# Routing spread over three blocks, queries between scores and values, weights split earlier, FFN blocks staggered

## The chip, the core and the metric

## The reference, cut to what matters

3327 tokens with 256 features (padded to 3328, 26 tiles of 128). A masked attention over a random graph, then a feed-forward layer with routing: each token picks 2 of 64 experts, an expert takes the first 256 picks in token order, and since all experts share W1 and W2 the layer is one dense FFN per token times a gate.

```python
q, k, v = xn @ Wq.T, xn @ Wk.T, xn @ Wv.T           # xn = layernorm(x)
scores = where(adj.T, q @ k.T, -1e30)
x = x + where(adj.T, softmax(scores), 0) @ v
h = layernorm(x)
probs, idx = top_k(softmax(h @ router_w.T), 2)      # two experts of 64 per token
pos = arange(N) - offsets[sorted_e]                 # rank of a pick in its expert
keep = pos < 256
y = gelu(h @ w1.T + b1) @ w2.T + b2                 # 256 -> 1024 -> 256
out = x + y * (sum of the kept probs)
```

## The kernel before, in words

**Precision.** Every large product is made of three matmuls, hi by hi, hi by lo and lo by hi, with 256 columns each. ACT makes the hi part by a copy or an exponential (L681, L746), and DVE (L838) or POOL (L411, L443, L446) subtracts it from the full value to get the lo part.

**Steps.** Attention goes by 13 blocks of 256 queries and 13 units of 256 keys, 169 steps in all. Step `s` is unit `u` of block `b`. The order on each engine is written out by hand in a function `step(s)` per engine; nothing schedules it. In a step PE makes the scores of `s` (12 matmuls, `scores`, L494) and the value products of `s-16` (12 matmuls, `values`, L523). Between them lie ACT's mask, DVE's mask addition (L872) and running maximum (L890), the subtraction of the block's maximum 14 steps after the scores (DVE L937, on POOL for 3 units of 13, L405), two exponentials on ACT (L746, L747) and the lo part on POOL (L411). `score_ps` has two buffers, `pT_hi` and `pT_lo` three, and the `ring` of masked scores 17 slots.

**Once a block.** At `u` = 0 and 1 PE turns the block's maximum (L512), DVE reduces and spreads it (L925, L929) and PE turns it back (L520). At `u` = 3 the value sums of block `b-2` are complete: DVE's `residual` (L944 to L949) takes them out of `attn_ps`, and PE's first value product of the next block waits for it (`attn_taken`), since it writes the same banks. Then come the second norm (`moments` on DVE, `second_norm` on POOL, `normalise` on ACT), the turn of the normalised tokens (L543), their hi and lo parts, and the router's logits on PE (L551, L553), which wait for the lo part. `queries(b+1)` (12 matmuls) stands at `u` = 5 behind the scores and ahead of the values.

**Routing.** Every third block from the fifth on, a batch of 6 token tiles is routed on DVE by a chain of instructions of 128x384 elements (L993 to L1052), at `u` = 2, 5, 7, 11 and 12 of one block: the best expert, the second best, then ranks. PE gives, for each tile, the count of earlier picks in the tile (`before` product, L563) and the tile's totals (`ones` product, L564), and DVE adds the totals up tile by tile (L1028). Batches 3 and 4 are routed during the FFN.

**The end.** After the last score the kernel has 16 more value products. ACT and POOL run the exponentials and lo parts of 13 of them, then split W2 and W1 into hi and lo (8 copies on ACT, 8 subtractions on POOL), then do the last of the exponentials. The FFN takes 13 blocks: `hidden(b)` (48 matmuls), gelu and split on ACT and DVE, `output(b)` (48 matmuls), `result(b)` on DVE (L1107, L1109). `output(b)` waits for `y_taken`, the reading of the former output by `result(b-1)`.

**Queues.** All loads and stores of this part are issued by SP in one written order with its own waits.

## Time and profile before

| | |
|---|---|
| median of 3 runs | 790.3 us (789.95 to 796.1) |
| profiled execution | 790.88 us, its span 789.1 us |
| PE busy | 719.2 us, 91% of the span, 5920 matmuls |
| DVE, ACT, POOL busy | 515.6, 407.9, 317.9 us |
| mean granted clock | 0.972 |

PE busy is near the span, so the time is read by what keeps PE idle and by the stretches at the lower clock. The page's slices show both at once:

```profile
PE   4999999999988889997988999798897589999998
PEclk8999999999999999999899999999999889999999
```

Each digit is a fortieth of the span, in tenths. The lower digits in the middle come three times, at even distance, and once more near slice 31.

### The profile page before, as it was taken

How to read it: one execution, taken by the hardware profiler on the slowest of the kernel's cores; microseconds unless marked ns; L12 is line 12 of the kernel's file. 1: busy time of each engine (PE TensorE's matmuls, PEld its weight loads, DVE VectorE, ACT ScalarE, POOL GpSimd, SP SyncE). 2: the span in 40 equal slices, each digit the busy share in tenths (PEclk: the TensorE clock that was granted, in tenths of full speed). 3: DMA queues.
4: the chain of work that ended last, by engine and by line, in shares of the span. 5: the costliest groups of instructions: out<-in, count | busy, mean ns of one | idle time of the engine just before them, and what ended most of it. 6: DMA issues, size and time to landing. Idle time of an engine off the chain costs nothing.

```text
span 789.1 us, 15276 instructions
## 1 busy us (share of the span) xinstructions
PE 719.2 (91%) x5920; PEld 709.2 (90%) x5920; DVE 515.6 (65%) x956; ACT 407.9 (52%) x774; POOL 317.9 (40%) x336
## 2 busy tenths in 40 slices
PE   4999999999988889997988999798897589999998
PEld 4999999999988889997988999798896479999998
DVE  4788576766677786767778676777865246654434
ACT  4554555555654455554454655354555545455543
POOL 5433545454643445453444545343557900000000
PEclk8999999999999999999899999999999889999999
DMA  9001011111110201111020111100032513122210
GB/s 289 35 2 57 9 50 42 57 42 57 42 44 28 71 15 42 57 41 44 28 71 15 59 39 41 44 28 28 15 121 94 186 51 110 42 81 81 79 56 28
DMA packets 27337, 45.81 MB, mean 58 GB/s; under 512 B 3457, under 2 KB 15361, under 8 KB 27265
## 3 DMA queue, kind: packets, MB, share of 16 engines
q1 hardware_dynamic: 26448, 44.25, 16.7%
q8 instruction: 46, 0.75, 0.4%
q10 hardware_dynamic: 816, 0.59, 0.2%
q14 instruction: 27, 0.21, 0.1%
HBM read 31.20 MB, written 13.63 MB: 57 GB/s over the span
## 4 chain that ended last, share of the span: by engine, by line
PE 61%; DVE 18%; issue 9%; ACT 5%; POOL 5%; DMA 1%; DVEq 0%; ACTq 0%; SPq 0%; POOLq 0%
PE score_ps L455 8%; PE score_ps L457 8%; PE score_ps L456 8%; PE attn_ps L533 7%; PE attn_ps L535 6%; PE attn_ps L534 6%; PE attn_ps L455 4%; PE attn_ps L457 3%; PE attn_ps L456 3%; DVE ring L937 2%; DVE ring L872 2%; POOL pT_lo L411 2%; ACT ring L747 2%; DVE max_ps L890 2%; PE route_ps L551 1%
## 5 line engine op out<-in xcount | busy, mean ns | idle before, releaser
L411 POOL TENSOR_TENSOR pT_lo<-ring,pT_hi 128x512 fp32r<-128x512 f32 x169 | 219.7, 1302 | 276.2 <-ACT ring L747 269.7
L746 ACT ACTIVATE pT_hi<-ring 128x512 fp32r<-128x512 f32 x169 | 106.2, 628 | 242.5 <-DVE ring L937 163.9
L533 PE MATMUL attn_ps<-v_hi,pT_hi 128*128 128x258 f32 x676 | 200.8, 297 | 31.8 <-DVE x L949 19.3
L455 PE MATMUL score_ps<-qT_hi,xnT_hi 128*128 128x256 f32 x780 | 220.0, 282 | 0.0
L456 PE MATMUL score_ps<-qT_lo,xnT_hi 128*128 128x256 f32 x780 | 218.5, 280 | 0.0
L457 PE MATMUL score_ps<-qT_hi,xnT_lo 128*128 128x256 f32 x780 | 218.1, 280 | 0.0
L872 DVE TENSOR_TENSOR ring<-score_ps,no_edge 128x512 f32<-128x512 f32 x169 | 116.5, 689 | 125.5 <-PE score_ps L457 107.8
L535 PE MATMUL attn_ps<-v_hi,pT_lo 128*128 128x258 f32 x676 | 194.5, 288 | 0.0
L534 PE MATMUL attn_ps<-v_lo,pT_hi 128*128 128x256 f32 x676 | 194.2, 287 | 0.0
L533 PEld LDWEIGHTS attn_ps<-v_hi,pT_hi 128*128 128x128 f32 x676 | 130.7, 193 | 35.4 <-issue 20.0
L455 PEld LDWEIGHTS score_ps<-qT_hi,xnT_hi 128*128 128x128 f32 x780 | 149.5, 192 | 0.0
L456 PEld LDWEIGHTS score_ps<-qT_lo,xnT_hi 128*128 128x128 f32 x780 | 149.0, 191 | 0.0
L457 PEld LDWEIGHTS score_ps<-qT_hi,xnT_lo 128*128 128x128 f32 x780 | 148.7, 191 | 0.0
L534 PEld LDWEIGHTS attn_ps<-v_lo,pT_hi 128*128 128x128 f32 x676 | 131.8, 195 | 0.0
L535 PEld LDWEIGHTS attn_ps<-v_hi,pT_lo 128*128 128x128 f32 x676 | 131.5, 195 | 0.0
L747 ACT ACTIVATE ring<-ring 128x512 f32<-128x512 f32 x169 | 104.0, 615 | 0.0
L709 ACT ACTIVATE no_edge<-edges_sb 128x512 bf16<-128x512 uint8 x156 | 95.9, 614 | 6.3 <-DVE ring L872 6.3
L890 DVE TENSOR_TENSOR max_ps<-ring,max_ps 128x512 f32<-128x512 f32 x130 | 89.9, 692 | 1.6
L937 DVE TENSOR_TENSOR ring<-ring,shift_ps 128x512 f32<-128x512 f32 x130 | 87.7, 678 | 0.5 <-PE shift_ps L520 0.5
L838 DVE TENSOR_TENSOR v_lo<-ring,v_hi 128x512 fp32r<-128x512 f32 x52 | 34.7, 690 | 46.5 <-ACT v_hi L681 46.5
L455 PE MATMUL attn_ps<-xnT_hi,v_hi 128*128 128x256 f32 x208 | 58.9, 283 | 3.4 <-issue 2.8
L456 PE MATMUL attn_ps<-xnT_lo,v_hi 128*128 128x256 f32 x208 | 58.4, 281 | 0.0
(144 smaller groups left out, 1053.5 us busy)
## 6 DMA issues: line engine op xcount, KB each, us to landing
edges_sb<-in_edges SPq DMA_DIRECT2D x13, 832.0 KB, 4.5
x<-in_x SPq DMA_DIRECT2D x13, 256.0 KB, 2.7
x_out<-x SPq DMA_DIRECT2D x13, 256.0 KB, 2.0
xhatT_out<-rT_hi SPq DMA_DIRECT2D x13, 256.0 KB, 2.1
xhatT_out<-rT_lo SPq DMA_DIRECT2D x13, 256.0 KB, 2.5
qT_hi<-xhatT_out SPq DMA_DIRECT2D x13, 256.0 KB, 2.7
qT_lo<-xhatT_out SPq DMA_DIRECT2D x13, 256.0 KB, 3.0
ring<-x_out SPq DMA_DIRECT2D x13, 256.0 KB, 4.6
```

What stands on the lines that cost most here:

```text
L411: g.tensor_tensor(pT_lo[:, h % 3], slot(h), pT_hi[:, h % 3], ALU.subtract).then_inc(probs_split, 1)
L455: pe.matmul(out_ps, lhs[0], rhs[0], start=start, stop=False)
L456: pe.matmul(out_ps, lhs[0], rhs[1], start=False, stop=False)
L457: return pe.matmul(out_ps, lhs[1], rhs[0], start=False, stop=stop)
L533: pe.matmul(attn_ps[t][:, 0:VW], hi, v_tiles[0][:, m], start=(m == 0), stop=False)
L534: pe.matmul(attn_ps[t][:, 0:D], hi, v_tiles[1][:, m, 0:D], start=False, stop=False)
L535: mm = pe.matmul(attn_ps[t][:, 0:VW], lo, v_tiles[0][:, m], start=False, stop=(m == TILES - 1))
L746: a.activation(pT_hi[:, h % 3], slot(h), ACT.Exp).then_inc(exp_hi_out, 1)
L747: a.activation(slot(h), slot(h), ACT.Exp).then_inc(exp_out, 1)
L872: v.tensor_tensor(slot(s), score_ps[s % 2][:], no_edge[:, s % 2], ALU.add).then_inc(masked, 1)
L890: v.tensor_tensor(max_ps[:], slot(s), so_far, ALU.max).then_inc(max_seq, 1)
L937: v.tensor_tensor(two, two, shift_ps[:, 0:B].unsqueeze(1).to_broadcast([P, 2, B]), ALU.subtract) \
```

## The change

Five edits.

1. Routing of a batch is written as 16 small functions, called one per step over three blocks (`route(i, at, u)`). `at` is the block within the batch, and the calls stand at `u` = 1, 6, 7, 8, 10 and 11. The ranks are summed by PE: `ranks(i)` now makes 12 matmuls in `route_ps` where it made 2, and stands at `u` = 0 of the third block. DVE's six additions of totals become one.
2. `queries(b+1)` moves from `u` = 5 to `u` = 3, between the scores and the values there; its hi and lo parts follow at `u` = 3 and 4. The norm, turn and logits of block `b-2` move one to two steps later.
3. W1 is loaded in four pieces, three during the last block of scores, and ACT and POOL split them in steps `u` = 9 to 12 of that block. ACT splits W2 in the steps after it. POOL splits W2 behind its last lo part. The 3 subtractions of POOL in the last value block move to DVE.
4. The loads of SP are reordered accordingly, and `load_xhatT` runs further ahead.
5. In the FFN, PE makes `hidden(b+1)` ahead of `output(b)`, and DVE makes `result(b-1)` behind `hidden_lo` of block `b`.

```diff
-        w1nat = edges_sb[:, 0:KC * F * 4].bitcast(F32).rearrange("p (k f) -> p k f", k=KC)
+        w1_at = [TILES * B + p * KC * B * 4 for p in range(FP - 1)] + [0]
+        w1nat = [edges_sb[:, at:at + KC * B * 4].bitcast(F32).rearrange("p (k f) -> p k f", k=KC) for at in w1_at]
...
         def batch_in(b):
 
             i, at = divmod(b - PAIRS - 2, PAIRS)
-            return i if at == 0 and i >= 0 else None
+            return (i, at) if i >= 0 and b <= BLOCKS else (None, None)
+
+        def pool_shifts(c):
+            return POOL_SHIFTS if c < BLOCKS - 1 else ()
+
+        def shifts_by_dve(h):
+
+            c, u = divmod(h, UNITS)
+            return DVE_SHIFTS * c + u + 1 - sum(i <= u for i in pool_shifts(c))
...
+            def load_w1(p):
+                sp.wait_ge(masks, ALL - UNITS if p == FP - 1 else ALL - 2 * UNITS)
+                sp.dma_start(w1nat[p], w1T_in[:, p * B:(p + 1) * B].rearrange("(k p) f -> p k f", p=P)).then_inc(w1_in[p], 16)
+
+            def load_w2(p):
+                sp.wait_ge(probs_split, FREE[p] - RING + 1)
                 sp.dma_start(pair_slot[p], w2T_in[2 * p * P:(2 * p + 2) * P].rearrange("(f p) d -> p f d", p=P)) \
-                    .then_inc(w2_in, 16)
-            load_xhatT(1)
-            store_x1(BLOCKS - 2)
-            store_xhatT(BLOCKS - 2)
+                    .then_inc(w2_in[p], 16)
...
+            load_xhatT(0)
+            for p in range(FP):
+                load_w1(p)
+            for p in range(FP):
+                load_w2(p)
+            load_xhatT(1)
+            for b in range(3):
                 load_final(b)
+            store_x1(BLOCKS - 2)
+            for b in range(3, 9):
+                load_final(b)
+            store_xhatT(BLOCKS - 2)
+            for b in range(9, BLOCKS - 1):
+                load_final(b)
+            load_xhatT(2)
...
+                if u == 6 and b >= 2:
+                    second_norm(b - 2)
                 ahead = s - SHIFT_AT + 1
-                if 0 <= ahead < ALL and ahead % UNITS in POOL_SHIFTS:
+                if 0 <= ahead < ALL and ahead % UNITS in pool_shifts(ahead // UNITS):
                     shift(ahead)
                 if 0 <= s - SHIFT_AT < ALL:
                     probs_lo(s - SHIFT_AT)
-                if u == 4 and b >= 2:
-                    second_norm(b - 2)
-
-            for s in range(UNITS, ALL + UNITS):
...
+            for s in range(UNITS, ALL + SHIFT_AT):
                 step(s)
-
+            w1_lo(FP - 1)
             for p in range(FP):
                 pool.wait_ge(w2_hi_out, p + 1)
                 pair = slice(2 * p, 2 * p + 2)
                 g.tensor_tensor(w2T[1][:, pair], pair_slot[p], w2T[0][:, pair], ALU.subtract).then_inc(w2_split, 1)
-                pool.wait_ge(w1_hi_out, p + 1)
-                pair = slice(p * B, (p + 1) * B)
-                g.tensor_tensor(w1T[1][:, :, pair], w1nat[:, :, pair], w1T[0][:, :, pair], ALU.subtract) \
-                    .then_inc(w1_split, 1)
-            for s in range(ALL + UNITS, ALL + SHIFT_AT):
-                step(s)
-            second_norm(BLOCKS - 1)
+                if p == 0:
+                    second_norm(BLOCKS - 1)
...
+                pe.wait_ge(logits_taken, min(PAIRS * i + PAIRS + 2, BLOCKS))
+                flat = picked[:].rearrange("p t e -> p (t e)")
+                pe.matmul(route_ps[:, 0:n * E], before[:], flat[:, 0:n * E], start=True, stop=False)
+                for j in range(1, n):
+                    pe.matmul(route_ps[:, j * E:n * E], ones[:], flat[:, 0:(n - j) * E], start=False, stop=(j == n - 1))
+                for j in range(n):
+                    mm = pe.matmul(route_ps[:, ROUTE * E:(ROUTE + 1) * E], ones[:], flat[:, j * E:(j + 1) * E],
+                                   start=(j == 0), stop=(j == n - 1))
+                mm.then_inc(ranks_ready, 1)
...
-                if u == 5 and b + 1 < BLOCKS:
+                if u == 3 and b + 1 < BLOCKS:
                     queries(b + 1)
-                if u == 7 and b >= 2:
+                if u == 8 and b >= 2:
                     turn_xhat(b - 2)
-                if u == 9 and b >= 2:
+                if u == 11 and b >= 2:
                     logits(b - 2)
-                if u == 11 and batch_in(b) is not None:
-                    ranks(batch_in(b))
+                i, at = batch_in(b)
+                if u == 0 and i is not None and at == 2:
+                    ranks(i)
...
+            hidden(0)
+            for b in range(BLOCKS - 1):
+                hidden(b + 1)
                 if b == 0:
                     turn_xhat(BLOCKS - 1)
                 if b == 1:
                     logits(BLOCKS - 1)
-                if b == 2:
+                if b == 4:
                     ranks(last - 1)
-                if b == 5:
+                if b == 8:
                     ranks(last)
-                if b < BLOCKS - 1:
-                    output(b)
-                else:
-                    last_output(b)
+                output(b)
+            last_output(BLOCKS - 1)
...
-                if u == 5 and b >= 2:
+                if u == 3 and b + 1 < BLOCKS:
+                    queries_hi(b + 1)
+                if u == 6 and b >= 2:
                     normalise(b - 2)
-                if u == 6 and b + 1 < BLOCKS:
-                    queries_hi(b + 1)
-                if u == 8 and b >= 2:
+                if u == 9 and b >= 2:
                     router_hi(b - 2)
-                if u == 7 and batch_in(b) is not None:
-                    router_exps(batch_in(b))
-
-            for s in range(UNITS, ALL + UNITS):
-                step(s)
+                i, at = batch_in(b)
+                if u == 7 and i is not None and at == 0:
+                    router_exps(i)
+                if b == BLOCKS - 1 and UNITS - FP <= u < UNITS - 1:
+                    w1_hi(u - (UNITS - FP))
+                if b == BLOCKS and u == 2:
+                    w1_hi(FP - 1)
+                if b == BLOCKS and u in (4, 6, 8, 10):
+                    w2_hi(u // 2 - 2)
 
             def w2_hi(p):
-                act.wait_ge(w2_in, 16 * FP)
+                act.wait_ge(w2_in[p], 16)
                 copy(w2T[0][:, 2 * p:2 * p + 2], pair_slot[p]).then_inc(w2_hi_out, 1)
 
             def w1_hi(p):
-                act.wait_ge(w1_in, 16)
-                copy(w1T[0][:, :, p * B:(p + 1) * B], w1nat[:, :, p * B:(p + 1) * B]).then_inc(w1_hi_out, 1)
-
-            act.wait_ge(scores_ready, ALL)
-            for p in range(FP):
-                w2_hi(p)
-                w1_hi(p)
-            for s in range(ALL + UNITS, ALL + SHIFT_AT):
+                act.wait_ge(w1_in[p], 16)
+                act.wait_ge(scores_ready, ALL - UNITS + F // P)
...
-            normalise(BLOCKS - 1)
...
+            def gate_ranks(i):
+                n = batch_size(i)
                 dve.wait_ge(ranks_ready, i + 1)
-                for j in range(ROUTE):
-                    dve.wait_ge(gate_seq, 2 + GATE_STEPS * i + j)
-                    if j < n:
-                        v.tensor_tensor(queue[:, j + 1], queue[:, j], q_ps[:, j * E:(j + 1) * E], ALU.add) \
-                            .then_inc(gate_seq, 1)
-                    else:
-                        dve.sem_inc(gate_seq, 1)
+                gated(i, 0)
+                v.tensor_tensor(cand[:, 0:n], route_ps[:, 0:n * E].rearrange("p (t e) -> p t e", t=n),
+                                queue[:].unsqueeze(1).to_broadcast([P, n, E]), ALU.add).then_inc(gate_seq, 1)
+                gated(i, 1)
+                v.tensor_tensor(queue[:], route_ps[:, ROUTE * E:(ROUTE + 1) * E], queue[:], ALU.add) \
+                    .then_inc(ranks_taken, 1)
...
+            def route(i, at, u):
+                if at == 0:
+                    if u == 1:
+                        route_best(i)
+                    if u == 6:
+                        route_shift(i)
+                    if u == 7:
+                        route_ties(i)
+                    if u == 8:
+                        route_order(i)
+                    if u == 10:
+                        route_first(i)
+                    if u == 11:
+                        route_rest(i)
+                if at == 1:
+                    if u == 1:
+                        route_ties2(i)
+                    if u == 6:
+                        route_order2(i)
+                    if u == 7:
+                        route_second(i)
+                    if u == 8:
+                        route_picks(i)
+                if at == 2:
+                    if u == 1:
+                        gate_ranks(i)
+                    if u == 6:
+                        gate_kept(i)
+                    if u == 7:
+                        gate_weigh(i)
+                    if u == 8:
+                        gate_sums(i)
+                    if u == 10:
+                        gate_inverse(i)
+                    if u == 11:
+                        gate(i)
...
-                if u == 2:
+                if u == 2 and b < BLOCKS:
                     copy_shift(b - 1)
-                if u == 4 and c >= 0:
+                if u == 4 and b + 1 < BLOCKS:
+                    queries_lo(b + 1)
+                if u == 5 and c >= 0:
                     moments(c)
-                if u == 6 and b + 1 < BLOCKS:
-                    queries_lo(b + 1)
-                if u == 8 and c >= 0:
+                if u == 9 and c >= 0:
                     router_lo(c)
-                if u == 10 and c >= 0:
+                if u == 12 and c >= 0:
                     take_logits(c)
+                i, at = batch_in(b)
                 if i is not None:
-                    if u == 2:
-                        route_shift(i)
-                        route_first(i)
-                    if u == 5:
-                        route_rest(i)
-                    if u == 7:
-                        route_second(i)
-                    if u == 11:
-                        gate_queue(i)
-                    if u == 12:
-                        gate(i)
+                    route(i, at, u)
...
+                if b > 0:
+                    result(b - 1)
+            result(BLOCKS - 1)
```

How the order moves, first on DVE. This is block 5, `u` = 2 and 3, before; `sums` to `x` is `residual`, on which PE's next value product waits.

```order
L876 COPY shift_sb<-shift_ps 128x256 [waits pool_shifted]
L993 TENSOR_REDUCE best<-logits_sb 128x6 [waits logits_taken]
L994 TENSOR_TENSOR router_exp<-logits_sb,best 128x384 [waits route_seq]
L1000 TENSOR_TENSOR cand<-logits_sb,best 128x384
L1001 TENSOR_TENSOR cand<-cand,rev 128x384 [waits route_seq]
L1002 TENSOR_REDUCE best<-cand 128x6 [waits route_seq]
L1003 TENSOR_TENSOR first<-rev,best 128x384 [waits route_seq]
L944 TENSOR_SCALAR sums<-attn_ps 128x2 [waits x1_in1,values_done,route_seq]
L946 RECIPROCAL inv_sum<-sums 128x2 [waits finish_seq]
L949 SCALAR_TENSOR_TENSOR x<-attn_ps,inv_sum,x 128x256 [waits finish_seq]
L949 SCALAR_TENSOR_TENSOR x<-attn_ps,inv_sum,x 128x256
```

The same place in the changed program, from the end of `u` = 1:

```order
L1026 TENSOR_REDUCE best<-logits_sb 128x6 [waits logits_taken]
L903 TENSOR_TENSOR ring<-score_ps,no_edge 128x512 [waits scores_ready,probs_split,masks]
L968 TENSOR_TENSOR ring<-ring,shift_ps 128x512
L921 TENSOR_TENSOR max_ps<-ring,max_ps 128x512 [waits max_seq,masked]
L907 COPY shift_sb<-shift_ps 128x256 [waits pool_shifted]
L975 TENSOR_SCALAR sums<-attn_ps 128x2 [waits x1_in1,values_done]
L977 RECIPROCAL inv_sum<-sums 128x2 [waits finish_seq]
L980 SCALAR_TENSOR_TENSOR x<-attn_ps,inv_sum,x 128x256 [waits finish_seq]
L980 SCALAR_TENSOR_TENSOR x<-attn_ps,inv_sum,x 128x256
```

Of the six routing instructions ahead of `sums` none is left there; the one that remains (`best`) stands a step earlier.

On PE, block 2, `u` = 3, where the scores end and the values of the next block begin; before:

```order
L456 MATMUL score_ps<-qT_lo,xnT_hi 128x256
L457 MATMUL score_ps<-qT_hi,xnT_lo 128x256
L533 MATMUL attn_ps<-v_hi,pT_hi 128x258 [waits attn_taken,probs_split]
L534 MATMUL attn_ps<-v_lo,pT_hi 128x256
L535 MATMUL attn_ps<-v_hi,pT_lo 128x258
```

and with the change, where the 12 matmuls of the queries begin behind the same score:

```order
L479 MATMUL score_ps<-qT_lo,xnT_hi 128x256
L480 MATMUL score_ps<-qT_hi,xnT_lo 128x256
L478 MATMUL q_ps<-xnT_hi,a_hi 128x256 [waits q_split]
L479 MATMUL q_ps<-xnT_lo,a_hi 128x256
L480 MATMUL q_ps<-xnT_hi,a_lo 128x256
...
L480 MATMUL q_ps<-xnT_hi,a_lo 128x256
L556 MATMUL attn_ps<-v_hi,pT_hi 128x258 [waits attn_taken,probs_split]
L557 MATMUL attn_ps<-v_lo,pT_hi 128x256
L558 MATMUL attn_ps<-v_hi,pT_lo 128x258
```

The wait for `attn_taken` now stands behind 12 matmuls more.

On ACT near the last value products, `xnT_hi` is the hi part of W1 or W2; before:

```order
L746 ACTIVATE pT_hi<-ring 128x512 [waits values_done,shifted]
L747 ACTIVATE ring<-ring 128x512
L681 ACTIVATE xnT_hi<-ring 128x512 [waits w2_in,scores_ready]
L681 ACTIVATE xnT_hi<-edges_sb 128x2x256 [waits w1_in]
L681 ACTIVATE xnT_hi<-ring 128x512 [waits w2_in]
L681 ACTIVATE xnT_hi<-edges_sb 128x2x256 [waits w1_in]
L681 ACTIVATE xnT_hi<-ring 128x512 [waits w2_in]
L681 ACTIVATE xnT_hi<-edges_sb 128x2x256 [waits w1_in]
L681 ACTIVATE xnT_hi<-ring 128x512 [waits w2_in]
L681 ACTIVATE xnT_hi<-edges_sb 128x2x256 [waits w1_in]
L746 ACTIVATE pT_hi<-ring 128x512 [waits values_done,shifted]
L747 ACTIVATE ring<-ring 128x512
```

and with the change, in the steps `u` = 3 to 6 of block 13:

```order
L775 ACTIVATE pT_hi<-ring 128x512 [waits values_done,shifted]
L776 ACTIVATE ring<-ring 128x512
L711 ACTIVATE xnT_hi<-ring 128x512 [waits w2_in0]
L775 ACTIVATE pT_hi<-ring 128x512 [waits values_done,shifted]
L776 ACTIVATE ring<-ring 128x512
L775 ACTIVATE pT_hi<-ring 128x512 [waits values_done,shifted]
L776 ACTIVATE ring<-ring 128x512
L782 ACTIVATE xhat<-x,shift,rstd 128x256 [waits xhat_turned,norm2_ready]
L782 ACTIVATE xhat<-x,shift,rstd 128x256
L711 ACTIVATE xnT_hi<-ring 128x512 [waits w2_in1]
```

The eight copies in a row are gone from ahead of the last pair of exponentials; single copies stand between pairs of exponentials, and so does `normalise` (`xhat`).

## Rows read from the trace of the kernel before

**Rows 1.** The page: the span.

```profile
span 789.1 us, 15276 instructions
```

**Rows 2.** Waits on PE: total us, times, longest us.

```profile
PE attn_ps L533 <- DVE x L949: 19.3, 12, 4.8
PE route_ps L551 <- DVE rT_lo L838: 10.3, 6, 2.7
PE shift_ps L520 <- DVE max_cols L929: 6.9, 4, 2.1
```

**Rows 3.** Windows: stretch, length, busy PE, PEld, DVE, ACT, POOL, clock, DMA, GB/s.

```profile
288.95:330.07 41.12, 40.53 (x342) 40.16 (x343) 28.55 (x52) 23.46 (x43) 21.38 (x19) 1.00 0.13 47
234.72:288.49 53.77, 44.13 (x345) 43.49 (x344) 42.50 (x80) 23.88 (x45) 21.86 (x19) 0.94 0.11 37
370.73:424.85 54.12, 44.51 (x344) 43.88 (x344) 42.49 (x80) 23.88 (x45) 21.87 (x19) 0.91 0.10 36
507.06:561.26 54.20, 44.57 (x344) 43.95 (x344) 42.49 (x80) 23.87 (x45) 21.86 (x19) 0.91 0.06 21
```

**Rows 4.** Timeline of PE: start, duration, instruction, [idle before <-releaser].

```profile
239.56 0.36 PE L533 MATMUL attn_ps<-v_hi,pT_hi 128*128 128x258 f32 x1 [4.83 <-DVE x L949]
...
288.95 0.36 PE L533 MATMUL attn_ps<-v_hi,pT_hi 128*128 128x258 f32 x1 [0.46 <-DVE x L949]
```

**Rows 5.** Timeline of DVE, then POOL, at the first of these waits.

```profile
234.75 1.51 DVE L994 TENSOR_TENSOR router_exp<-logits_sb,best 128x384 f32<-128x384 f32 x1
236.18 0.55 DVE L1000 TENSOR_TENSOR cand<-logits_sb,best 128x384 f32<-128x384 f32 x1
...
234.59 1.26 POOL L411 TENSOR_TENSOR pT_lo<-ring,pT_hi 128x512 fp32r<-128x512 f32 x1 [1.78 <-ACT ring L747]
```

**Rows 6.** Window, one stretch at the lower clock.

```profile
625.60:635.80 10.20, 3.49 (x16) 3.49 (x17) 0.44 (x3) 0.00 (x0) 6.65 (x6) 0.50 0.01 2
```

**Rows 7.** Timeline of PE, the first product of value block 0.

```profile
72.29 0.39 PE L533 MATMUL attn_ps<-v_hi,pT_hi 128*128 128x258 f32 x1 [1.02 <-POOL pT_lo L411]
```

**Rows 8.** Timeline of PE, rank products, then router products 64 columns wide.

```profile
270.95 0.34 PE L563 MATMUL route_ps<-picked,before 128*128 128x384 bf16 x1
271.12 0.33 PE L564 MATMUL q_ps<-picked,ones 128*128 128x384 bf16 x1
...
131.46 0.24 PE L553 MATMUL route_ps<-rwT,rT_lo 128*128 128x64 f32 x1
131.54 0.30 PE L551 MATMUL route_ps<-rwT,rT_hi 128*128 128x128 f32 x1
```

**Rows 9.** Windows from the last score to the FFN, and the steady FFN.

```profile
590.10:641.50 51.40, 35.26 (x262) 32.99 (x262) 18.76 (x39) 25.43 (x46) 34.47 (x30) 0.90 0.34 115
660.00:785.90 125.90, 125.35 (x1079) 124.89 (x1077) 61.41 (x132) 62.69 (x135) 0.00 (x0) 1.00 0.19 62
```

**Rows 10.** Timeline of PE, waits between the last score and the FFN.

```profile
598.78 0.36 PE L533 MATMUL attn_ps<-v_hi,pT_hi 128*128 128x258 f32 x1 [1.06 <-DVE x L949]
...
632.31 0.58 PE L533 MATMUL attn_ps<-v_hi,pT_hi 128*128 128x258 f32 x1 [8.96 <-POOL pT_lo L411]
...
644.31 0.36 PE L455 MATMUL attn_ps<-xnT_hi,v_hi 128*128 128x256 f32 x1 [2.82 <-issue]
```

**Rows 11.** Timeline of ACT, then POOL, around the split of the weights.

```profile
618.38 0.63 ACT L746 ACTIVATE pT_hi<-ring 128x512 fp32r<-128x512 f32 x1
...
619.43 0.62 ACT L681 ACTIVATE xnT_hi<-ring 128x512 fp32r<-128x512 f32 x1
...
631.00 1.25 POOL L411 TENSOR_TENSOR pT_lo<-ring,pT_hi 128x512 fp32r<-128x512 f32 x1
```

**Rows 12.** Timeline of DVE late in the FFN.

```profile
779.01 0.69 DVE L838 TENSOR_TENSOR v_lo<-ring,v_hi 128x512 fp32r<-128x512 f32 x1 [2.26 <-ACT v_hi L681]
...
774.95 0.42 DVE L1107 TENSOR_TENSOR block_max<-attn_ps,b_sb 128x256 f32<-128x256 f32 x1 [3.04 <-PE attn_ps L457]
775.41 0.48 DVE L1109 SCALAR_TENSOR_TENSOR ring<-block_max,gates,ring 128x256 f32<-128x256 f32 x1
```

200 lines of the change are left out of this document (125 added, 75 removed).

## The prediction, made before the changed kernel ran

> **What bounds the kernel.** I read the page's span and PE's share, then who makes PE wait, then windows by block, then the timeline around the waits. PE is the bound: in a plain block of queries it is busy 40.53 of 41.12 us [rows 3], in the steady FFN 125.35 of 125.9 us [rows 9]. So the time falls only by idle PE, by the lower clock, or by less PE work. The waits say where PE idles: on DVE's `residual` (19.3 us), on the router's lo part (10.3) and on the spread maximum (6.9) [rows 2]. These are not spread evenly. The three blocks with a routing batch take 53.77, 54.12 and 54.20 us where a plain one takes 41.12, with the same work on PE, and DVE is busy 42.5 us in each against 28.55 [rows 3]. The timeline gives the cause: PE waits 4.83 us on `residual` [rows 4], and just before DVE was in the routing chain, whose `router_exp` instruction began at 234.75 [rows 5]. The other two waits of such a block are the longest of their lines, 2.7 and 2.1 us [rows 2]. The clock falls with them: 1.00 in the plain block, 0.94 and 0.91 in the three [rows 3].
>
> **Routing in single steps.** Per batch DVE's chain ahead of `residual` disappears, and so do those ahead of the router's lo part and the maximum. The most a step now gets is two instructions of 0.55 us [rows 5], beside 28.55 / 13 = 2.2 us of its other work in a step of 41.12 / 13 = 3.16 us. The routing itself is 42.5 - 28.55 = 14 us of DVE; spread over three blocks it gives 28.55 + 14 / 3 = 33.2 us of work in a block of about 40.7, so it fits on average, and a delay inside a step is covered: `score_ps` has two buffers, so a mask may come a step late, and a shift stands two steps ahead of its product. The block should fall to the length of the plain one: 53.77 + 54.12 + 54.20 - 3 x 41.12 = **-38.7 us**. This takes the lost clock with it. For what is left I bound: nothing, or one instruction that runs 1.0 us longer (1.51 against 0.55 us for the same shape, [rows 5]) and shows in full once in each of the nine blocks that now carry routing, 9 us. I take **+1.5**, near the lower end, since DVE still has 7 us idle a block.
>
> **Queries between scores and values.** In plain blocks PE waits 0.46 us on `residual` [rows 4]. The 12 matmuls of `queries` now stand ahead of that wait: the steady FFN's 1079 matmuls in 125.9 us [rows 9] give 0.117 each, 1.4 us. That covers 0.46, in the seven plain and three routed blocks from 2 to 11 (blocks 12 and 13 make no queries), and the 1.02 us at value block 0 as well [rows 7]: 10 x 0.46 + 1.02 = **-5.6 us**. What is queued behind it: ACT's `queries_hi` waits for PE inside `u` = 3 with the next mask behind it, about 1.4 us later than its exponentials; the exponential of the next step has two steps to its product, so I cost it at nothing. If that cover were gone it would cost up to 1.4 us a block.
>
> **The rank products.** PE made two products of 384 columns, 0.17 us each [rows 8], 0.34. Now it makes one of 384, five that fall from 320 to 64 columns, and six of 64. The first six have 1344 columns, at 0.17 / 384 per column 0.60 us; a product with 64 columns takes 0.08 us of PE [rows 8], six of them 0.48. That is 1.08, or 0.75 more, in four batches, and about 0.1 in the last: **+3.1 us**. Bounds: all 1728 columns at the column's price, +1.7; each small product as dear as one of 256 columns (0.117), +4.4. At `u` = 0 the ranks also wait for `take_logits` of the step before, which DVE does right behind the maximum that PE waits for anyway; it hides behind `turn_max`.
>
> **From the last score to the FFN.** PE is busy 35.26 of 51.40 us there, 16.1 idle [rows 9], and 2.82 more ahead of the first output [rows 10]. The largest part is one wait of 8.96 us on POOL [rows 10], which worked through the eight weight subtractions before its last lo part. It brought a stretch of 10.2 us at half clock with PE busy for 3.49 [rows 6], so 1.7 us were lost. In all 18.9 + 1.7 = 20.6 us. The change takes away the eight copies and subtractions from ahead of the last exponential; W1 goes into the last block of scores, where POOL is busy only about 21 of 41 us [rows 3]; `hidden(1)` fills the 2.82. What remains: 1.06 us on `residual` in block 13, where no scores and no queries cover it [rows 10]. Between, PE needs 12 x 0.117 = 1.40 us a step, ACT 1.05 for its pair of exponentials (618.38 to 619.43), POOL 1.25 [rows 11]. But with three `pT` buffers these run in a ring: 1.40 + 1.05 + 1.25 and some 0.1 for each of four hand-overs (my estimate) is 4.1 us for three steps, 1.37 each against PE's 1.40. So nothing is spare, and what ACT and POOL do in between reaches PE in part: five weight copies of 0.52 [rows 11], `normalise` and `router_hi` as three more (1.6), `second_norm` at under one lo part (1), in all 5.2 us, and at most 8 with the exchange of lo part and shift at `u` = 9, where DVE and ACT wait for each other. I take 4.6. Left are 1.06 + 4.6 = 5.7 us: **-14.9 us**. The bounds are 1.06 and 9 us left, -19.5 and -11.6. After the last lo part POOL still splits W2, with `second_norm` between, which must wait for DVE's `residual` and `moments`; each gelu waits for its piece, while PE has `hidden(0)` and `hidden(1)`, 11.2 us, to do. That cover is thin only for `normalise` and the turn behind `hidden(1)`.
>
> **The FFN.** PE was full, so the stagger gains nothing inside. It costs at the end: `last_output` needs `y_taken` of `result(11)`, which DVE now does behind `hidden_lo(12, 3)`, and that needs ACT's copy, which waits for the end of `output(11)`. A copy of 0.52 [rows 11], a subtraction of 0.69 [rows 12], then add, multiply-add, add: 0.42, 0.48, 0.42 [rows 12]: **+2.5 us**. In the other blocks the same chain lies beside the 5.6 us of `hidden`. Routing of batch 3 at FFN block 5 adds eight instructions to it, the six large ones at 0.55 us, and may show 1 us of it; I leave that in the range.
>
> **Sum.** -38.7 + 1.5 - 5.6 + 3.1 - 14.9 + 2.5 = -52.1. Against the profiled execution, 790.9 us (span 789.1 and 1.8 around it, [rows 1]), this is 738.8; that execution lies 0.6 us above the median of the runs shown, which I leave in the rounding: **739 us**.
>
> **Rivals.**
> 1. *The routing instructions meet POOL.* `router_exp` took 1.51 us and the next one of the same shape 0.55; POOL's L411 ran from 234.59 to 235.85, and the long one ended 0.41 after it [rows 5]. So an instruction of DVE that starts beside one of POOL waits it out. Before, a chain of five paid this once; alone in its step each may pay it, some twelve a batch, 12 x 1.0 us more on DVE over three blocks, 4 a block, and POOL may be held in turn. Against: 33.2 + 4 is still below 40.7. If it shows as 1 us in each of nine blocks, 739 + 9 - 1.5 gives 747 us. Chance 0.12. The Trainium skill's page "SBUF — State Buffer", section "SBUF: two separate sides", states this as a rule: VectorE with two inputs in SBUF and a GpSimd instruction that reads SBUF share a port pair as an exclusive lock, and the later one is blocked until the first is through. By this rule, the 0.41 us behind POOL's end agrees.
> 2. *The ring of the last values runs slower, or a weight comes late.* ACT works in order, so a copy of W2 that waits for its load holds the exponentials. For: the ring has no slack. Against: the loads are issued some steps ahead. Then a wait like the 8.96 us comes back, with its clock: 739 + 9 + 1.7 gives 750 us. Chance 0.09.
> 3. *It doesn't do what it says.* The waits on `residual`, lo part and maximum come back in other steps, since DVE's work is the same: half of 38.7 stays, 758 us. Against: DVE idles 12.6 us in a plain block [rows 3]. Chance 0.03.
> 4. *Slower: the staggered FFN is bound by ACT and DVE.* A gelu now stands on ACT behind a hi copy that waits for the former `output`, and the next `hidden` waits for that gelu. If this ring doesn't close within PE's 11.2 us a block, the work of ACT, 62.69 us in 125.9 [rows 9] or 5.5 a block, lies bare: 12 x 5.5 = 66, 805 us. It decides the sign from 52 / 12 = 4.3 us a block on. Against: the last gelu of a block ends about 4 us into `output`, and its reader starts at 5.6 + 4.2. Chance 0.02.
>
> **How the numbers follow.** My forecast gets 0.74. With the better bounds (1.5, 1.4 and 4.6 less) the sum is 731, the low end; the high end, 753, takes in rivals 1 and 2 with 3 us for their own spread. Rivals 3 and 4 and what lies under 731 are left out. About 1%, 8 us, can be told from no change here. All cases but rival 4 are faster by more than that: faster 0.97, slower 0.02, and 0.01 for a mixture of losses that ends within 8 us.
>
> **What would show it.** Windows of all blocks from 2 to 11 should be 40.7 us long, 41.4 where the ranks stand, at clock 1.00. No wait of PE on `residual` in them, one of about 1 us in block 13. The timeline should show no wait of PE above 2 us between the last score and the FFN, and none in the FFN but about 2.5 us ahead of the last output. Wrong would be: routing blocks that stay above 42 us, a lower clock past the start, or an ACT that waits for the load of W2.

## The result

The changed kernel takes 735.38 us (median of 4 runs, 734.87 to 735.74) against 791.42 us for the kernel before (median of 4, 789.95 to 796.1). The ratio is 0.9282, 95% interval 0.9241 to 0.9323. The forecast was 739 us, 731 to 753. The profiled execution took 735.74 us, its span 734.0, 55.1 us less than [rows 1]; the sum had said 52.1. So the kernel gained 3 us more than the sum had said, and two parts of the sum missed by more than that, in opposite directions.

The page of the changed kernel, span, busy time and granted clock:

```profile
span 734.0 us, 15337 instructions
...
PE 708.3 (97%) x5962; PEld 702.6 (96%) x5962; DVE 495.9 (68%) x932; ACT 408.9 (56%) x774; POOL 315.3 (43%) x333
...
PEclk9999999999999999999999999999989999999999
```

PE now fills 97% of the span. The stretches at the lower clock in the three routed blocks, which had pulled their mean to 0.94, 0.91 and 0.91 [rows 3], are gone, and one notch of the line is left, in block 12. The waits of PE (us in total, times, longest us) answer to [rows 2]:

```profile
PE attn_ps L556 <- POOL pT_lo L432: 5.8, 4, 4.4
PE attn_ps L478 <- DVE block_max L1208: 2.7, 1, 2.7
...
PE attn_ps L556 <- DVE x L980: 1.5, 2, 1.1
...
PE route_ps L567 <- ACT xhat L782: 0.7, 1, 0.7
```

The 19.3 us on `residual` have become 1.5, in blocks 12 and 13. The waits on the router's lo part and on the spread maximum have no line. The wait of 8.96 us on POOL [rows 10] is gone too, but two waits are new: 4.4 us on POOL in one piece, in block 12, and 2.7 us on the reading of an output. Windows of the changed kernel (stretch, length, busy PE, PEld, DVE, ACT, POOL, clock, DMA share, GB/s), from one turn of the maximum to the next as far as 546.20, then to the FFN, then the FFN to PE's end:

```profile
220.23:260.29 40.06, 40.06 (x345) 40.06 (x344) 31.97 (x59) 23.78 (x45) 21.57 (x19) 1.00 0.14 49
300.35:341.25 40.90, 40.90 (x357) 40.77 (x356) 30.92 (x59) 23.36 (x44) 21.50 (x19) 1.00 0.14 48
...
502.33:546.20 43.87, 38.99 (x320) 38.63 (x319) 30.50 (x55) 23.71 (x44) 22.97 (x20) 0.96 0.21 67
546.20:578.40 32.20, 28.98 (x223) 27.32 (x223) 18.80 (x38) 19.95 (x37) 25.04 (x21) 0.95 0.54 164
578.40:730.80 152.40, 149.66 (x1278) 148.90 (x1276) 74.24 (x154) 78.56 (x163) 5.17 (x6) 0.99 0.20 67
```

The first is a block with routing instructions, the second one with the rank products: PE is never idle in either. Cut at the same places, turns of the maximum and the first `hidden`, the two traces compare so:

| stretch | before | after | change | forecast |
|---|---|---|---|---|
| start to the first turn | 66.3 | 65.6 | -0.7 | 0 |
| blocks 1 to 11 | 483.5 | 436.8 | -46.7 | -39.2 |
| block 12 | 41.0 | 43.9 | +2.9 | -2.1 |
| to the first `hidden` | 44.3 | 32.2 | -12.1 | -11.4 |
| FFN, to PE's last matmul | 150.9 | 152.4 | +1.5 | +0.5 |

(The forecast column deals out the terms of the sum: the maximum's wait of the third routed block, 2.1, falls into block 12, the 2.8 us ahead of the first output into the FFN, and two, one and two of the five rank products into the second, fourth and fifth row.) The second row gained 7.5 us more than forecast, the third lost 5.0.

### The profile page after: what moved, and what is told of

It reads as the page before. It is cut to its first block, busy times and chain, and to the rows that moved or that the text cites. A ratio compares the mean times of both kernels' runs of the same rounds, so it can differ in the third digit from the quotient of the medians.

```text
span 734.0 us, 15337 instructions
## 1 busy us (share of the span) xinstructions
PE 708.3 (97%) x5962; PEld 702.6 (96%) x5962; DVE 495.9 (68%) x932; ACT 408.9 (56%) x774; POOL 315.3 (43%) x333
## 4 chain that ended last, share of the span: by engine, by line
PE 87%; issue 4%; DVE 3%; POOL 3%; ACT 2%; DMA 1%; SPq 0%; DVEq 0%; POOLq 0%; ACTq 0%
PE score_ps L478 11%; PE score_ps L480 11%; PE score_ps L479 11%; PE attn_ps L556 10%; PE attn_ps L558 10%; PE attn_ps L557 10%; PE attn_ps L478 4%; PE attn_ps L479 4%; PE attn_ps L480 4%; POOL pT_lo L432 1%; PE max_ps L535 1%; DMA ring<-in_x 1%; PE q_ps L480 1%; PE q_ps L479 1%; PE q_ps L478 1%
## 5 line engine op out<-in xcount | busy, mean ns | idle before, releaser
L556 PE MATMUL attn_ps<-v_hi,pT_hi 128*128 128x258 f32 x676 | 197.0, 291 | 7.4 <-POOL pT_lo L432 5.8
L557 PE MATMUL attn_ps<-v_lo,pT_hi 128*128 128x256 f32 x676 | 191.3, 283 | 0.0
L558 PE MATMUL attn_ps<-v_hi,pT_lo 128*128 128x258 f32 x676 | 191.2, 283 | 0.0
L478 PEld LDWEIGHTS score_ps<-qT_hi,xnT_hi 128*128 128x128 f32 x780 | 147.0, 188 | 0.0
L479 PEld LDWEIGHTS score_ps<-qT_lo,xnT_hi 128*128 128x128 f32 x780 | 146.7, 188 | 0.0
L556 PEld LDWEIGHTS attn_ps<-v_hi,pT_hi 128*128 128x128 f32 x676 | 128.3, 190 | 8.8 <-POOL pT_lo L432 8.2
L557 PEld LDWEIGHTS attn_ps<-v_lo,pT_hi 128*128 128x128 f32 x676 | 129.1, 191 | 0.0
L558 PEld LDWEIGHTS attn_ps<-v_hi,pT_lo 128*128 128x128 f32 x676 | 128.6, 190 | 0.0
L968 DVE TENSOR_TENSOR ring<-ring,shift_ps 128x512 f32<-128x512 f32 x133 | 89.9, 677 | 1.8 <-PE shift_ps L543 1.8
L711 ACT ACTIVATE v_hi<-ring 128x512 fp32r<-128x512 f32 x52 | 32.8, 632 | 49.6 <-PE attn_ps L480 48.3
```

The source lines that it names most:

```text
L478: pe.matmul(out_ps, lhs[0], rhs[0], start=start, stop=False)
L479: pe.matmul(out_ps, lhs[0], rhs[1], start=False, stop=False)
L556: pe.matmul(attn_ps[t][:, 0:VW], hi, v_tiles[0][:, m], start=(m == 0), stop=False)
L557: pe.matmul(attn_ps[t][:, 0:D], hi, v_tiles[1][:, m, 0:D], start=False, stop=False)
L558: mm = pe.matmul(attn_ps[t][:, 0:VW], lo, v_tiles[0][:, m], start=False, stop=(m == TILES - 1))
```

## Experiments

Times are medians of 4 runs; kernels measured together share their runs of the kernel before (791.87 us for the first four, 790.86 for the next four, 790.97 for the last two).

### Block 12: who held the exponentials

The timeline of the changed kernel around the wait of 4.42 us, SP, then ACT, POOL and PE:

```profile
533.72 0.32 SPq L304 DMA_DIRECT2D xhatT_out<-rT_hi  x1
...
535.55 7.94 SPq L332 DMA_DIRECT2D edges_sb<-in_w1T  x4
...
532.39 0.58 ACT L711 ACTIVATE rT_hi<-route_ps 128x512 fp32r<-128x512 f32 x1
539.87 0.63 ACT L711 ACTIVATE xnT_hi<-edges_sb 128x512 fp32r<-128x512 f32 x1 [6.91 <-DMA edges_sb<-in_w1T]
...
542.14 1.27 POOL L432 TENSOR_TENSOR pT_lo<-ring,pT_hi 128x512 fp32r<-128x512 f32 x1 [7.03 <-ACT ring L776]
...
543.46 0.58 PE L556 MATMUL attn_ps<-v_hi,pT_hi 128*128 128x258 f32 x1 [4.42 <-POOL pT_lo L432]
```

PE's line names POOL, but POOL had itself been idle for 7.03 us behind ACT. The one that stood still is ACT, for 6.91 us, at its first W1 copy. The load had been free to go since the masks of block 11, but SP issues in order, and ahead of it stands the store of the router's tokens of block 10 (533.72), which waits for `router_lo` at `u` = 9 of block 12, the same step in which ACT wants W1. The first experiment issues these loads ahead of that store.

```diff
+                if b == BLOCKS - 1:
+                    for p in range(FP - 1):
+                        load_w1(p)
                 load_residual(b)
                 if b >= 2:
                     store_xhatT(b - 2)
...
             load_xhatT(0)
-            for p in range(FP):
-                load_w1(p)
+            load_w1(FP - 1)
```

> The changed kernel with the three early W1 loads issued by SP at the start of block 12, ahead of the load of the residual and the store of the router's transposed tokens, behind which they stand now. Theory (SP's order): in the changed kernel the first W1 load is issued at 535.55, after the store that waits for block 12's router_lo; ACT reaches its W1 copy and waits 6.91 us for the landing, and PE stands idle 4.42 us with a stretch at half clock behind it. Early loads take both away: block 12 falls from 43.88 to about 38.3 us, the kernel by 5.5 to 8 us, to 727.5 to 730 us. Rival A (POOL): the wait is made by POOL's W1 subtractions, which stand between lo parts in u = 10 to 12; then it stays, 735 us. Rival B: the wait moves to the next late thing, the W2 loads, at less than its size: 731 to 733.

Measured: 728.84 us (728.15 to 730.47), ratio 0.921 (0.9192 to 0.9227), 6.5 us less than the changed kernel. In its trace SP issues the three loads at 512.32:

```profile
512.32 1.72 SPq L308 DMA_DIRECT2D edges_sb<-in_w1T  x3
```

The windows of block 12, then of the stretch to the first `hidden`:

```profile
501.91:540.71 38.80, 37.69 (x321) 37.32 (x319) 30.21 (x55) 23.31 (x44) 23.84 (x20) 1.00 0.24 76
540.71:572.28 31.57, 27.68 (x223) 26.13 (x223) 19.21 (x39) 20.48 (x39) 24.20 (x21) 1.00 0.55 167
```

Block 12 falls from 43.87 to 38.80 us and its clock rises from 0.96 to 1.00. SP's order was the cause; POOL's subtractions are still there, and rival A is out. Block 12 and the stretch behind it give 5.7 us of the gain. In the profiled executions another 1.5 us lie in the FFN, which this edit doesn't touch: there the clock stayed up at the last output, as the next section shows.

### The end: waiting for the former output to be read

ACT, DVE and PE of the changed kernel at the last output:

```profile
720.80 0.63 ACT L711 ACTIVATE v_hi<-ring 128x512 fp32r<-128x512 f32 x1 [0.78 <-PE attn_ps L480]
...
721.46 0.69 DVE L869 TENSOR_TENSOR v_lo<-ring,v_hi 128x512 fp32r<-128x512 f32 x1 [0.72 <-ACT v_hi L711]
722.07 0.42 DVE L1208 TENSOR_TENSOR block_max<-attn_ps,b_sb 128x256 f32<-128x256 f32 x1
...
722.92 0.42 DVE L1208 TENSOR_TENSOR block_max<-attn_ps,b_sb 128x256 f32<-128x256 f32 x1
...
723.39 0.42 PE L478 MATMUL attn_ps<-xnT_hi,v_hi 128*128 128x256 f32 x1 [2.69 <-DVE block_max L1208]
```

The chain is that of the forecast, link by link: copy, subtraction, addition, addition. It took 2.69 us where 2.5 were forecast. What was not forecast is the clock behind it. The windows at the lower clock in the changed kernel:

```profile
542.70:549.50 6.80, 6.04 (x32) 5.61 (x33) 3.99 (x7) 3.37 (x7) 6.80 (x6) 0.50 0.38 117
723.60:727.00 3.40, 3.40 (x17) 3.40 (x17) 0.26 (x1) 0.00 (x0) 0.00 (x0) 0.50 0.24 82
```

```diff
+        last_ps = [q_ps[:], route_ps[:]]
...
             def last_output(b):
-                pe.wait_ge(y_taken, 2 * b)
+                pe.wait_ge(ranks_taken, len(BATCHES))
...
-                        mm = split_product(y_ps[t][:, 0:D], (hT_hi[:, f, cols], hT_lo[:, f, cols]),
+                        mm = split_product(last_ps[t][:, 0:D], (hT_hi[:, f, cols], hT_lo[:, f, cols]),
```

> The changed kernel whose last FFN output is written to the banks q_ps and route_ps, so it no longer waits for the reading of the former output. Theory (the wait for y_taken is real cost, with its half clock): the 2.69 us of PE idle ahead of the last output go, and the stretch of 3.4 us at half clock behind them, 1.7 us: 735.4 - 4.4 = 731.0. Rival A: the wait is only moved, since the fourth part of the last output needs the same copy and subtraction of ACT and DVE: at most 1 us is gained, since the first parts of the output hide little. Rival B: the half clock at the end belongs to the run and not to the wait: 732.7.

Measured: 730.81 us (730.17 to 731.56), ratio 0.9232 (0.9217 to 0.9247), 4.6 us less. The FFN window of that kernel:

```profile
577.24:725.20 147.96, 147.90 (x1278) 147.32 (x1276) 74.24 (x154) 78.49 (x163) 5.15 (x6) 1.00 0.21 69
```

152.40 became 147.96 with the same 1278 matmuls, at clock 1.00: 4.4 us for the wait and the lower clock behind it together. The kernel with the early W1 loads tells them apart. Its last output waits the same 2.69 us, but no lower clock follows:

```profile
717.28 0.39 PE L480 MATMUL attn_ps<-xnT_hi,v_hi 128*128 128x256 f32 x1 [2.69 <-DVE block_max L1210]
```

The window of its FFN:

```profile
572.28:723.21 150.93, 148.18 (x1278) 147.38 (x1276) 74.25 (x154) 78.49 (x163) 5.12 (x6) 1.00 0.21 67
```

So the wait alone costs 150.93 - 147.96 = 3.0 us, and the lower clock, where it comes, 152.40 - 150.93 = 1.5 us. It came in two of the five profiled executions that have this wait (here and with the turn and logits in their old steps), and not with the early W1 loads, the queries back at `u` = 5 or the routing grouped again. Rival A is out, and rival B is half right: the lower clock follows the wait in some executions only.

> The changed kernel with both edits, the early W1 loads and the last output in other banks. Theory: the two are far apart and add up, 735.4 - 7 - 4.4 = 724 us, within 722 to 727. Rival: a shared cause (a general lack of slack in the ring of three buffers) gives only part of the two together, 728 or more.

Measured: 726.08 us (724.73 to 726.72), ratio 0.9174 (0.9159 to 0.919). The two gains, 6.5 and 4.6, would give 724.3; 9.3 of their 11.1 us are there. Stretch by stretch they add nearly in full: block 12 takes 38.80 us, as with the early loads alone, and the FFN 148.36 against 147.96 with the other banks alone. What is missing was most likely counted twice. Of the profiled executions of the single edits, the one with the early loads also gained the 1.5 us of clock at the last output, and the one with the other banks also had a shorter block 12, 42.96 us with a wait of 3.50, which is not its doing.

### The stagger of the FFN by itself

```diff
-            hidden(0)
             for b in range(BLOCKS - 1):
-                hidden(b + 1)
+                hidden(b)
...
                 output(b)
+            hidden(BLOCKS - 1)
             last_output(BLOCKS - 1)
```

> The changed kernel with the FFN in its old order, hidden(b) then output(b) and result(b) behind its own block, all else kept; the turn and the logits of block 12 stand one FFN block later. Theory: the stagger gains nothing inside; serial order loses the opening (about 2.8 us ahead of output(0), a little more because W2's parts come late) and gains the end (2.69 us and 1.7 us of half clock): 733 to 736 us, no difference. Rival (the stagger hides waits in the inner blocks too, since PE's next hidden covers ACT and DVE): serial is slower by 0.5 us in each block, 741 us or more.

Measured: 733.98 us (733.49 to 735.26), ratio 0.9274 (0.9259 to 0.9289), 1.4 us less than the staggered kernel. PE's opening wait in the serial one:

```profile
585.20 0.37 PE L478 MATMUL attn_ps<-xnT_hi,v_hi 128*128 128x256 f32 x1 [2.52 <-issue]
```

The window:

```profile
577.05:729.01 151.96, 149.44 (x1278) 148.88 (x1276) 74.21 (x154) 76.14 (x163) 5.11 (x6) 0.99 0.21 67
```

151.96 against 152.40: serial order pays at the opening, with 3.4 us at the lower clock behind the wait (from 585.4), what the stagger pays at the end. Inside, nothing is hidden that was not hidden before. The stagger is worth its place only with the end mended, as above.

### Routing: place or amount

The routing instructions of the changed kernel, grouped again (`best`, `router_exp`, `cand`, `cand`, `best`, `first` ahead of `residual`), all else kept:

```diff
             def route(i, at, u):
                 if at == 0:
-                    if u == 1:
-                        route_best(i)
-                    if u == 6:
-                        route_shift(i)
...
+                    if u == 2:
+                        route_best(i)
+                        route_shift(i)
+                        route_ties(i)
+                        route_order(i)
+                        route_first(i)
```

> The changed kernel with the routing instructions of a batch grouped again: five calls (best to first) at u = 2 ahead of the residual, two at u = 5, three at u = 7 of the first block, the rank addition at u = 1 and the other gate calls at u = 12 of the third. Same instructions, same queries between scores and values. Theory (place, not amount): the chain of some 4 us ahead of the residual gives PE a wait of 3 to 3.6 us, since the queries cover 1.4; the gate chain gives 1 to 1.5 us ahead of the spread maximum; each brings a stretch at half clock of 1.7 us: 5 to 8 us in each of three batches, 750 to 760 us. Rival (amount): DVE's total work is the same, so the time is too, 735 to 738.

Measured: 754.57 us (750.92 to 756.15), ratio 0.9537 (0.9504 to 0.9569), 19.2 us more. DVE and PE at the first batch:

```profile
228.67 1.55 DVE L1031 TENSOR_TENSOR router_exp<-logits_sb,best 128x384 f32<-128x384 f32 x1
...
232.37 0.15 DVE L975 TENSOR_SCALAR sums<-attn_ps 128x2 f32<-128x2 f32 x1
...
233.39 0.41 PE L556 MATMUL attn_ps<-v_hi,pT_hi 128*128 128x258 f32 x1 [3.38 <-DVE x L980]
```

The window of that block:

```profile
219.33:264.68 45.35, 41.97 (x344) 41.80 (x343) 36.57 (x64) 23.77 (x45) 22.82 (x18) 0.96 0.12 43
```

Place decides: the wait is 3.38 us, as forecast from 4.83 less the 1.4 of the queries, and the block takes 45.35 us where the spread one takes 40.06. The same blocks of the other two batches take 45.70 and 47.19 us; they also hold a wait of 1.76 us on the spread maximum, where 1 to 1.5 were expected. Not all of the 38.7 us comes back, since here the queries still cover a part and the wait on the router's lo part stays away.

### The queries by themselves

Two kernels: the changed one with `queries` back at `u` = 5, and the kernel before with only the queries moved to `u` = 3.

```diff
-                if u == 3 and b + 1 < BLOCKS:
+                if u == 5 and b + 1 < BLOCKS:
                     queries(b + 1)
```

> The changed kernel with queries(b+1) back at u = 5, their hi and lo parts at u = 6. Theory 1 (idle column understates): each uncovered wait on the residual costs 0.735 us from matmul to matmul against 0.117 without it, 0.62 each: ten of them and about 1.3 at value block 0 give 7.5 us, 742.9. Theory 2 (the prediction's price, the idle column): 0.46 each and 1.02, 5.6 us, 741.0. Rival: the gain of a plain block came from the later turn and logits alone, then 735 to 737.

> The kernel before with only the queries moved from u = 5 to u = 3, their parts at u = 3 and 4. Theory: seven plain blocks gain 0.62 each, value block 0 gains 1.2, and the three routed blocks, whose wait is 4.83, gain the full 1.4 of the 12 matmuls each: 4.3 + 1.2 + 4.2 = 9.7 us against the kernel before. Rival (the routed waits are bound by ACT or POOL behind DVE): the routed blocks gain nothing, 5.5 us.

Measured: 741.93 us (741.44 to 744.47; ratio 0.939, 0.9369 to 0.9411) for the first, 6.5 us more than the changed kernel; between the two prices, so the medians alone don't choose. The traces do: from the first turn of the maximum to block 12 this kernel takes 445.1 us against 436.8, 8.3 us more, which is above both prices; 1.3 of it are at value block 0 and 0.70 in each of ten blocks. Elsewhere its trace is 2.6 us shorter, mostly by less time at the lower clock. 780.09 us (778.35 to 780.94; ratio 0.9862, 0.984 to 0.9885) for the second, 10.8 us less than before, 9.7 expected. That agreement is in part luck: blocks 1 to 11 of its trace are 14.8 us shorter (468.6 against 483.5), and 6.1 us are lost again from block 12 on, where 23.8 us are at the lower clock instead of 10.2. Its routed waits are 3.50 us where they were 4.83, so its rival is out. PE at the wait in the first:

```profile
150.17 0.28 PE L480 MATMUL score_ps<-qT_hi,xnT_lo 128*128 128x256 f32 x1
150.90 0.35 PE L556 MATMUL attn_ps<-v_hi,pT_hi 128*128 128x258 f32 x1 [0.46 <-DVE x L980]
```

A plain block of the first, then of the second:

```profile
141.12:181.88 40.76, 40.30 (x344) 40.14 (x343) 27.71 (x51) 23.36 (x44) 21.44 (x18) 1.00 0.14 48
```

```profile
98.54:138.55 40.01, 40.01 (x345) 40.01 (x344) 27.84 (x51) 23.47 (x44) 21.43 (x18) 1.00 0.14 49
```

The column says 0.46 us idle, but from one matmul's start to the next are 0.73 us where 0.117 would do: the wait costs 0.62. The block is longer by 40.76 - 40.06 = 0.70. And in the kernel before, moving the queries alone takes the plain block from 41.12 [rows 3] to 40.01, 1.1 us, more than the wait on `residual`. The rest is the wait on the router's lo part, which goes with it. DVE in the kernel before, then in the one with the queries moved:

```profile
207.20 0.69 DVE L838 TENSOR_TENSOR qT_lo<-q_ps,qT_hi 128x512 fp32r<-128x512 f32 x1 [1.09 <-ACT qT_hi L681]
...
212.34 0.69 DVE L838 TENSOR_TENSOR rT_lo<-route_ps,rT_hi 128x512 fp32r<-128x512 f32 x1 [0.64 <-ACT rT_hi L681]
```

```profile
193.98 0.68 DVE L838 TENSOR_TENSOR qT_lo<-q_ps,qT_hi 128x512 fp32r<-128x512 f32 x1
```

In the old place DVE stood 1.09 us for ACT's copy of the queries, two steps ahead of the router's lo part, on which PE then waited (0.16 us in the idle column in a plain block). In the new place DVE does not wait for it, and PE waits neither on `residual` nor on the lo part.

### The later turn and logits

```diff
-                if u == 8 and b >= 2:
+                if u == 7 and b >= 2:
                     turn_xhat(b - 2)
-                if u == 11 and b >= 2:
+                if u == 9 and b >= 2:
                     logits(b - 2)
```

> The changed kernel with moments, second_norm, normalise, turn, router parts, logits and their taking back in the steps they had before (4, 4, 5, 7, 8, 9, 10). Theory: the wait of PE on the router's lo part comes back, 0.157 us idle in the old trace but 0.433 from matmul to matmul, so 0.32 in each of ten blocks and 12: 3 to 4 us, 738.5 to 739.5; more if a routing instruction at u = 7 or 8 falls ahead of router_lo (up to 2 us in each of three batches, 745). Rival: the steps have no effect, 735.4.

Measured: 729.91 us, ratio 0.923 (0.9213 to 0.9246), 5.5 us *less* than the changed kernel, against both expectations (one of its four runs took 2975.7 us, for no known reason, and is no part of the comparison; the other three took 729.55 to 730.19, with a median of 729.62). The inner blocks take 40.0 to 40.2 us, as with the later steps, so with the queries at `u` = 3 these have no use of their own. (With the queries at `u` = 5 they have: the kernel above takes 40.76 us a block, the one before 41.12.) Between the two traces 4.8 of the 6.2 us are in block 12, 39.11 against 43.88, and the rest lies ahead of the first turn, where nothing was changed. SP and ACT in block 12:

```profile
529.27 8.98 SPq L332 DMA_DIRECT2D edges_sb<-in_w1T  x4
...
534.62 0.63 ACT L711 ACTIVATE xnT_hi<-edges_sb 128x512 fp32r<-128x512 f32 x1 [3.67 <-DMA edges_sb<-in_w1T]
```

The store stands earlier, so W1 comes earlier, and ACT waits 3.67 us where it waited 6.91. If that is the whole of it, the old steps are worth nothing once W1 is early:

> Early W1 loads, last output in other banks, and the turn and logits in their old steps as well. Theory: the old steps gained 5.5 us in the changed kernel only because block 12's router parts, and with them the store that stood ahead of W1 on SP, came 5 us earlier; with the W1 loads already early there is nothing left to gain, and the time is that of the kernel with both edits, 726, within 1 us. Rival: the old steps are better in themselves, 5 us more, 721.

Measured: 725.69 us (725.34 to 726.68), ratio 0.9179 (0.9161 to 0.9196), against 726.08 without the old steps. It is the whole of it, within the 1 us that was allowed.

### The ring of the last values

```diff
-                if b == BLOCKS and u in (4, 6, 8, 10):
-                    w2_hi(u // 2 - 2)
...
+            for p in range(FP):
+                w2_hi(p)
             router_exps(len(BATCHES) - 2)
```

> The kernel with both edits, and the four W2 copies of ACT moved from u = 4, 6, 8, 10 of block 13 to behind the last exponentials. Theory 1 (the prediction's): the ring of the last values has no spare time, each copy of 0.52 reaches PE in part, so PE's waits on POOL and ACT in block 13 (0.35, 0.67, 0.82, 0.20) shrink by some 1.5 us, 724.5. Theory 2: PE is the slower member of the ring, the waits come from the norm and the exchange with DVE, and the copies cost nothing: 726. Either way the later W2 parts could show as a wait in the first FFN blocks of up to 2 us.

Measured: 723.49 us (723.28 to 724.67), ratio 0.915 (0.9135 to 0.9165), the fastest kernel here, 2.6 us under the one with both edits. The stretch from the last turn to the first `hidden` in the kernel with both edits, then in this one:

```profile
539.89:571.45 31.56, 27.69 (x222) 26.15 (x223) 19.22 (x39) 20.49 (x39) 24.21 (x21) 1.00 0.54 167
```

```profile
541.50:571.80 30.30, 27.35 (x223) 26.14 (x224) 20.02 (x39) 20.82 (x39) 23.46 (x21) 1.00 0.56 174
```

It is 1.26 us shorter, and no wait shows in the FFN. The other 1.3 us between the medians have no place in the two traces, whose executions took 724.73 and 724.67 us; so the gain rests on this stretch and not on the medians. The four copies of 0.52 reached PE with 1.26 of their 2.1 us.

## Why the prediction was right, and where it was wrong

**Routing, -38.7 and +1.5 left over.** Right in mechanism, and the leftover is zero: every block from 2 to 11 takes 40.06 us, or 40.90 with the ranks, at clock 1.00. The grouped kernel shows that the place of the chain was the cause; no run spreads the routing alone in the kernel before. Rival 1 (single instructions meet POOL) is real as an event, in the changed kernel too. DVE, then POOL:

```profile
286.50 1.62 DVE L1077 TENSOR_TENSOR cand<-rev,best 128x384 f32<-128x384 f32 x1
...
286.42 1.29 POOL L432 TENSOR_TENSOR pT_lo<-ring,pT_hi 128x512 fp32r<-128x512 f32 x1 [0.27 <-ACT ring L776]
```

`router_exp` takes 0.55 us there, but this instruction of the same shape takes 1.62 and ends 0.41 us behind POOL's. In each of the first three batches one instruction takes this long and three others 0.66 to 1.23 us, four and not twelve, and in blocks 2 to 11 they cost nothing, since PE has no idle time there. The Trainium skill, "SBUF — State Buffer", section "SBUF: two separate sides", states that of two such instructions the later is blocked until the first is through; these rows agree.

**Queries, -5.6.** Right in mechanism, too small. The step that was off is the price of a wait: I took the idle column, 0.46, which counts from the modelled end of the matmul ahead; from start to start it is 0.62. And I counted the covered wait alone, where the move also frees DVE from 1.09 us of waiting for ACT and so ends the wait for the router's lo part. A plain block gained 1.06 us, not 0.46. Over ten blocks that is 6 us; with 0.3 at value block 0 and the 1.5 of routing it makes up the 7.5 us.

**Rank products, +3.1.** The block with ranks is 0.84 us longer than one without, where the twelve products were put at 1.08: over by 0.24 a batch.

**Block 12, nothing forecast.** This is the step that was wrong. The text said that W1's split goes into a block where POOL has time, and checked POOL's load, not the load's place in SP's queue. Rival 2 had the mechanism, ACT in order behind a weight that comes late, but for W2, and its reason against, that the loads are issued some steps ahead, was not looked up in SP's order for W1. The wait was 4.42 us with a stretch of 6.8 us at the lower clock, and block 12 fell by 5.07 us once the loads were early. Two of the prediction's own signs of being wrong came with it, a lower clock past the start and an ACT that waits for a weight, W1 in place of W2. That the total still fell near the forecast is partly luck: this loss was made up by the gain of the queries, which was too small in the sum.

**To the first `hidden`, -14.9 with the opening of the FFN.** Right in mechanism: the stretch gained 12.1 against 11.4, though part of the lower clock from block 12 reaches into it. The term for the ring was too large. In the kernel with the early loads PE is idle for 31.57 - 27.68 = 3.9 us of this stretch; without the 1.06 on `residual` this leaves 2.8 us, where I had taken 4.6. The direction of the reasoning, no spare time in the ring, holds by the last experiment.

**The end, +2.5.** The chain was right within 0.2 us, and the wait costs 3.0 us in all. The lower clock behind it, 1.5 us, was left out, though the sum had counted just that for the old wait of 8.96 us; it comes in some executions only.

**Rivals 3 and 4** did not occur. PE has no wait inside the staggered FFN but the last.

## What to carry to other kernels

When work is moved earlier, its load must be earlier in the issuing queue too: read the whole order of that queue and what each entry ahead waits for, since an engine that works in order turns a late load into a stop of everything behind it, and the profile will name a third engine. Price a wait of TensorE from the start of one matmul to the start of the next, and add the lower clock that may follow a gap of a few us. An overlap that only shifts its exposed end, like the stagger here, gains when that end is mended as well.

## What the runs showed of the hardware

A gap on PE of the same length was followed by different stretches at the lower clock. The gap of 2.69 us ahead of the last output was followed by 3.4 us of it in two traces and by none in three. The gaps of 4.83, 4.84 and 4.83 us in the kernel before were followed by 3.4, 6.8 and 6.8. In block 12, 4.42 us in the changed kernel was followed by 6.8 and 3.50 in the one with the other banks by 3.4; gaps of 1.06 and 0.82 us in block 13 were followed by none. So the price of such a gap is a range, 3.0 or 4.4 us for the one of 2.69, and one trace shows one value of it.

Near the start the lower clock also came in some executions and not in others (none in the changed kernel's, 6.8 us in the kernel before's). But the time to the first turn of the maximum does not follow it: in the changed kernel and its variants it was 65.2 to 65.7 us in three executions without it, 64.0 to 65.1 in six with 3.4 us of it, and 66.0 in one with 6.8. This spread of 2 us, in a part where only the experiment on the queries changes anything, blurs a comparison of medians at that level.
